# Spacing out the embedding gathers of a fused recommendation kernel: POOL issues four chunks, then waits for mixed units

## The chip, the cores and the metric

The kernel runs on the 8 cores of one Trainium2 chip, each with its own 64 of 512 samples; the cores exchange nothing. The metric is device time in microseconds (us) of the slowest core, from one launch. In the profile PE is TensorE (PEld its weight loads), DVE VectorE, ACT ScalarE, POOL GpSimd, and SPq the queue of SyncE, which issues DMAs.

## What is computed

For each sample, 39 rows of 32 numbers are looked up in 39 tables. Three layers follow, each of which multiplies the looked-up fields with the hidden rows of the layer before, element by element, and mixes all the products with a weight. A small tower of three matrix products ends it.

```python
e = stack([tbl_f[ids[:, f]] for f in range(39)], axis=1)      # 512 x 39 x 32
hidden = e
for i in range(3):
    z = einsum('bmd,bnd->bmnd', e, hidden).reshape(B, -1, D)
    cur = relu(einsum('bcd,co->bod', z, W[i]) + b[i])          # 200 channels
    if i < 2:
        hidden, direct = cur[:, :100], cur[:, 100:]
    else:
        direct = cur
    finals.append(direct)
z = sum(concatenate(finals, axis=1), axis=-1)
h = relu(concatenate([z, dense_ctx], axis=1) @ W_top1 + b_top1)
y = relu(h @ W_top2 + b_top2) @ W_top3
```

## The kernel before

A core works on its 64 samples in 8 chunks of 8 samples. A pass is one layer of one chunk. All eight passes of layer 0 come first (LEAD is CHUNKS), then the eight of layer 1, then the eight of layer 2. A pass is cut into units: a unit is the set of products that DVE makes with one instruction, at most 7 tiles. Layer 0 has one unit in a pass, but the first two passes (and the last of all) are HALVED, so that units 1 and 2 belong to chunk 0, units 3 and 4 to chunk 1, and unit 5 to chunk 2. Layers 1 and 2 have five units in a pass.

Each unit goes through four steps. DVE multiplies (z, L582). ACT rounds the product to a short form (z_hi, L443), DVE takes the rest (z_lo, L596), and PE multiplies both with the split weights into PSUM (mix, L662); its last matmul raises units_mixed by 1. DVE makes the product of unit k+1 ahead of the rest of unit k. At the end of a pass ACT and DVE add two halves of the result (copied, L450 and L602), PE turns it (L677), and ACT adds the bias and stores the hidden rows to DRAM (L454, L476).

The looked-up rows come in three steps, and each is issued by an engine that runs its instructions in order:

- POOL issues 24 indirect DMAs (L421), three for each chunk, into the tile gathered, which has a place for every chunk. It waits for the ids and for nothing else.
- SP stores a chunk's rows into x_rows in DRAM (store_x, L288; L303 for chunk 0), twice over, for the pairs read past the end. store_x waits for the three gathers of its chunk.
- SP loads the pairs of a chunk (load_pairs: x_own L314, pairs L322). It waits until the chunk's stores have landed. The pairs have five slots, so from chunk 5 on it also waits for the products of the chunk five before.

The order of SP's queue is written out by hand: the store of chunk c+2 stands between the loads of chunk c and those of chunk c+1.

```python
store_x(0)
load_pairs(0)
store_x(1)
for c in range(1, CHUNKS - 1):
    if c == 1:
        store_x(2)
    load_pairs(c)
    if c + 2 < CHUNKS:
        store_x(c + 2)
load_raw(sp, FIRST_PIECE[1])
load_pairs(CHUNKS - 1)
```

Behind the last pairs come the first loads of layer 1: its weights (L263), fields (L342) and hidden (L332). The first product of layer 1 waits for fields and hidden.

Of the kernel before, what the change touches and what calls it, by code (L numbers as in the profile page):

```python
# [61 lines left out]
REPEATED_GATHERS = -(-(TURNS * PARTNER_TILES - 1) // GATHER_FIELDS)  # L62
X_ROWS = FIELDS + REPEATED_GATHERS * GATHER_FIELDS
assert X_ROWS >= max(groups * fields for groups, fields in zip(GROUPS, FIELD_TILES))

LAYERS = 3
TILES_OF = [PARTNER_TILES, sum(GRID_TILES), sum(GRID_TILES)]
# [83 lines left out]
def tower(nc, table, context_t, ids, identity, w0, w0_mirror, w1, w2, biases,  # L151
          w_top1, b_top1, w_top2, b_top2, w_top3, out):

    with ExitStack() as whole:
# [3 lines left out]
        def sem(name):  # L158
            return whole.enter_context(nc.semaphore(name))
# [71 lines left out]
        units_mixed = sem("units_mixed")  # L231
# [33 lines left out]
        def load_mirror(engine, n):  # L265
            _, first, count = PIECES[n]
            engine.dma_start(mirror[0:PAIR_ROWS, first:first + count], w0_mirror[:, first:first + count]
                             ).then_inc(mirror_loaded[n], 16)
# [141 lines left out]
        @block.gpsimd  # L410
        def _(pool):
            pool.wait_ge(ids_loaded, 16)

            pool.tensor_tensor(table_rows[0:GATHER], all_ids[0:GATHER, 0:CHUNKS, :],
                               all_ids[0:GATHER, CHUNKS:CHUNKS + 1, :].to_broadcast([GATHER, CHUNKS, GATHERS]),
                               ALU.add).then_inc(table_rows_made, 1)
            pool.wait_ge(table_rows_made, 1)

            def gather(c):
                for q in range(GATHERS):  # L420
                    pool.indirect_dma_start(  # L421
                        out=gathered[0:GATHER, c, q, :], out_offset=None, in_=table,
                        in_offset=bass.IndirectOffsetOnAxis(ap=table_rows[0:GATHER, c, q:q + 1].bitcast(U32), axis=0),
                    ).then_inc(gathered_chunk[c] if c else gathered_first[q], 16)

            for c in range(CHUNKS):
                gather(c)

        @block.scalar
# [109 lines left out]
        def _(dve):  # L539
            def fold(n):  # L540
                _, first, count = PIECES[n]
                dve.wait_ge(raw_loaded[n], 16)
                dve.wait_ge(mirror_loaded[n], 16)
                dve.tensor_tensor(piece_raw(n), piece_raw(n), mirror[0:PAIR_ROWS, first:first + count], ALU.add  # L544
                                  ).then_inc(w0_folded, 1)
# [6 lines left out]
            def wait_inputs(k):  # L552
                p, _, _ = UNITS[k]
                layer, c = PASSES[p]
                n = k - FIRST_UNIT[p]
                if layer == 0:
                    slot = c % PAIR_SLOTS

                    dve.wait_ge(pairs_loaded[slot][n], 16 * (c // PAIR_SLOTS + 1) * (2 if n == 0 else 1))
                elif n in PARTS:  # L560
                    g = GRID_PASSES.index(p)
                    part = PARTS[n]
                    dve.wait_ge(grid_loaded[g % GRID_SLOTS][part], 16 * PART_DMAS[part] * (g // GRID_SLOTS + 1))
# [226 lines left out]
```

## Time and profile before

| | |
|---|---|
| median of 3 runs | 404.81 us (404.6 to 405.02) |
| profiled execution, its own time | 404.72 us |
| its cores, first to last instruction | 397.3 to 402.9 us, core 3 the slowest |
| busy on core 3: PE, DVE, ACT, POOL | 356.1, 342.4, 217.8, 27.2 us |
| POOL's gathers on core 3 | 24, mean 1114 ns, first 4.71 us, last 36.67 us |

A span is what one core's instructions cover; the device time holds a little more. A line of a timeline gives start and duration of an instruction in us, its engine, the line of the code, the operation, out<-in by the program's names, shapes and count, and in brackets the idle time of the engine before it with what ended it. A gather's duration on POOL is the writing of its descriptors; when its data landed is seen from whoever waits for it.

### The profile page before, as it was taken

Reading aid. Unit: us, or ns where it says so; the run is one execution under the profiler, and the core shown is the slowest. Engines: PE = TensorE matmul, PEld = TensorE weight load, DVE = VectorE, ACT = ScalarE, POOL = GpSimd, SP = SyncE. Lnnn points to the kernel's source line nnn. Section 1 sums busy time; section 2 is a strip of 40 time slices with the busy share of each in tenths; the row PEclk is TensorE's granted clock in tenths of the full one; section 3 lists DMA queues with packets and bytes.
Section 4 is the critical chain, followed back from the end, with each engine's and each line's share of the span. In section 5 each row is a group of like instructions: output and inputs, shape, how many; then the busy total and the mean of one; then the engine's idle time right before and its main releaser. Section 6 shows DMA issues by size and latency. Waiting matters only on the chain.

```text
span 402.9 us, 5888 instructions; the slowest of 8 cores (397.3 to 402.9 us)
## 1 busy us (share of the span) xinstructions
PE 356.1 (88%) x2356; PEld 351.6 (87%) x2356; DVE 342.4 (85%) x234; ACT 217.8 (54%) x510; POOL 27.2 (7%) x29
## 2 busy tenths in 40 slices
PE   0065898688999999999999999999999999999982
PEld 0055898587999999999999999999999999999982
DVE  0332998799999999999999999999999999999620
ACT  1110557282666384747474656567675756666510
POOL 4786000000000000000000000000000000000000
PEclk9996699899999999999999999999999999999975
DMA  5477799997939786767767294986647382900000
GB/s 142 118 150 172 212 239 248 235 214 210 235 94 222 195 213 174 181 159 183 186 147 209 74 219 120 235 226 164 174 99 196 76 219 75 228 22 0 2 0 0
DMA packets 24067, 63.12 MB, mean 157 GB/s; under 512 B 7399, under 2 KB 12939, under 8 KB 23937
## 3 DMA queue, kind: packets, MB, share of 16 engines
q1 hardware_dynamic: 20725, 59.70, 57.8%
q10 hardware_dynamic: 2548, 2.74, 2.3%
q0 software_dynamic: 768, 0.32, 1.2%
q8 instruction: 18, 0.29, 0.3%
q14 instruction: 8, 0.07, 0.1%
HBM read 60.58 MB, written 2.17 MB: 156 GB/s over the span
## 4 chain that ended last, share of the span: by engine, by line
PE 72%; DMA 10%; DVE 7%; issue 4%; POOL 3%; SPq 3%; ACT 0%; DVEq 0%
PE mix L662 68%; DMA hidden<-hidden_rows 4%; DMA x_rows<-gathered 4%; POOL gathered L421 3%; DVE z_lo L596 3%; PE mix L677 2%; DVE z L582 1%; DVE w_split L549 1%; DMA gathered<-table,table_rows 1%; PE mix L708 1%; SPq L314 1%; DMA all_ids<-ids 1%; SPq L322 1%; SPq L288 1%; PE mix L684 0%
## 5 line engine op out<-in xcount | busy, mean ns | idle before, releaser
L662 PE MATMUL mix<-w_split,z_hi 126*128 126x400 f32 (+2 forms) x1104 | 223.8, 352 | 22.4 <-ACT z_hi L443 21.2
L662 PEld LDWEIGHTS mix<-w_split,z_hi 126*128 126x128 f32 (+2 forms) x1104 | 199.6, 192 | 22.9 <-issue 21.2
L443 ACT ACTIVATE z_hi<-z 126x1792 fp32r<-126x1792 f32 (+5 forms) x91 | 136.6, 1502 | 110.3 <-DVE z L582 94.8
L596 DVE TENSOR_TENSOR z_lo<-z,z_hi 126x1792 fp32r<-126x1792 f32 (+5 forms) x91 | 161.0, 1770 | 0.2 <-ACT z_hi L443 0.2
L662 PEld LDWEIGHTS mix<-w_split,z_lo 126*128 126x128 f32 (+2 forms) x1104 | 140.0, 196 | 13.8 <-DVE z_lo L596 9.6
L582 DVE TENSOR_TENSOR z<-fields,hidden 126x1792 f32<-126x1792 f32 (+3 forms) x81 | 144.7, 1787 | 8.3 <-PE mix L662 5.3
L662 PE MATMUL mix<-w_split,z_lo 126*128 126x200 f32 (+2 forms) x1104 | 141.5, 279 | 10.5 <-DVE z_lo L596 6.8
L488 ACT ACTIVATE mix<-mix,bias 100x32 f32<-100x32 f32 x176 | 45.0, 257 | 0.0
L450 ACT ACTIVATE copied<-mix 128x400 f32<-128x400 f32 x24 | 12.1, 505 | 45.3 <-PE mix L662 28.5
L488 ACT ACTIVATION_READ_ACCUMULATOR mix<-mix,bias 100x1 f32 x176 | 36.2, 206 | 0.0
L582 DVE TENSOR_TENSOR z<-pairs,x_own 117x1792 f32<-117x1792 f32 (+2 forms) x10 | 16.5, 1652 | 13.4 <-DMA pairs<-x_rows 13.4
L421 POOL DMA_INDIRECT gathered<-table,table_rows x24 | 26.7, 1114 | 6.5 <-issue 6.2
L602 DVE TENSOR_TENSOR copied<-mix,copied 128x400 f32<-128x400 f32 x24 | 13.6, 569 | 13.2 <-ACT copied L450 13.2
L677 PE MATMUL mix<-ident,copied 128*100 128x128 f32 x96 | 15.4, 285 | 5.9 <-DVE copied L602 5.9
L436 ACT ACTIVATE w_split<-w_raw 126x1400 fp32r<-126x1400 f32 (+4 forms) x12 | 13.9, 1155 | 9.3 <-issue 6.0
L549 DVE TENSOR_TENSOR w_split<-w_raw,w_split 126x1400 fp32r<-126x1400 f32 (+4 forms) x12 | 16.2, 1351 | 1.7 <-issue 0.9
L677 PEld LDWEIGHTS mix<-ident,copied 128*100 128x100 f32 x96 | 10.6, 133 | 6.2 <-issue 5.3
L454 ACT ACTIVATE activated<-mix,bias 100x256 f32<-100x256 f32 (+1 forms) x26 | 10.9, 456 | 1.3 <-PE mix L677 1.3
L544 DVE TENSOR_TENSOR w_raw<-w_raw,mirror 117x800 f32<-117x800 f32 (+1 forms) x2 | 1.8, 886 | 8.5 <-DMA mirror<-w_mirror 8.5
L708 PE MATMUL mix<-t,top 128*128 128x64 f32 x16 | 3.6, 421 | 0.0
L708 PEld LDWEIGHTS mix<-t,top 128*128 128x128 f32 x16 | 3.5, 333 | 0.0
L436 ACT ACT_TABLE_LOAD x1 | 1.3, 1283 | 4.0 <-issue 4.0
(21 smaller groups left out, 19.5 us busy)
## 6 DMA issues: line engine op xcount, KB each, us to landing
fields<-x_rows SPq DMA_DIRECT2D x16, 882.0 KB
fields<-x_rows SPq DMA_DIRECT2D x16, 756.0 KB
fields<-x_rows SPq DMA_DIRECT2D x16, 640.0 KB, 12.7
pairs<-x_rows SPq DMA_DIRECT2D x6, 819.0 KB
hidden<-hidden_rows SPq DMA_DIRECT2D x16, 252.0 KB
w_raw<-w SPq DMA_DIRECT2D x4, 689.1 KB
w_raw<-w SPq DMA_DIRECT2D x4, 590.6 KB
hidden<-hidden_rows SPq DMA_DIRECT2D x16, 128.0 KB, 11.0
```

Of the source, the lines that this page charges most:

```text
L421: pool.indirect_dma_start(out=gathered[0:GATHER, c, q, :], out_offset=None, in_=table, in_offset=bass.IndirectOffsetOnAxis(ap=table_rows[0 ...
L436: act.activation(piece_half(n, HI), piece_raw(n), ACT.Copy).then_inc(w_hi_made[n], 1)
L443: act.activation(z_hi[k % Z_SLOTS][area(k)], z[k % Z_SLOTS][area(k)], ACT.Copy).then_inc(hi_made, 1)
L450: act.activation(copied[:], mix[p % BANK_SLOTS][:, :, 0:MIX], ACT.Copy).then_inc(passes_copied, 1)
L488: last = act.activation(place, place, ACT.Relu, bias=bias[0:HIDDEN, layer, half:half + 1], accum_out=mixed[0:HIDDEN, part, CHUNK_BATCH * c ...
L549: dve.tensor_tensor(piece_half(n, LO), piece_raw(n), piece_half(n, HI).bitcast(F32), ALU.subtract).then_inc(w_lo_made[n], 1)
L582: dve.tensor_tensor(z[k % Z_SLOTS][rows, tiles], many, one.unsqueeze(1).to_broadcast([rows.stop, tiles.stop, CHUNK]), ALU.mult).then_inc(p ...
L596: dve.tensor_tensor(z_lo[k % Z_SLOTS][area(k)], z[k % Z_SLOTS][area(k)], z_hi[k % Z_SLOTS][area(k)].bitcast(F32), ALU.subtract).then_inc(l ...
L602: dve.tensor_tensor(copied[:], mix[p % BANK_SLOTS][:, :, MIX:2 * MIX], copied[:], ALU.add).then_inc(totals_made, 1)
L662: mm = pe.matmul(place[:, b, 0:len(halves) * MIX], part[k % Z_SLOTS][rows, i, P * b:P * (b + 1)], w[layer][rows, halves[0]:halves[-1] + 1, ...
L677: last = pe.transpose(turned(p)[:, b, P * half:P * (half + 1)], copied[:, b, HIDDEN * half:HIDDEN * (half + 1)], ident[:])
L708: mm = pe.matmul(t2_mix[h], top2[:, k, P * h:P * (h + 1)], t1[:, k], start=(k == 0), stop=(k == TOP1 // P - 1))
```

## The change

POOL issues the gathers of chunks 0 to 3 as before. Ahead of the gathers of chunk 4 it waits until 1 unit of layer 0 has been mixed by PE, ahead of those of chunk 5 until 2 have, and so on to 4 for chunk 7. Nothing else is touched.

```diff
+GATHERED_AHEAD = 3
 ...
             for c in range(CHUNKS):
+                if c > GATHERED_AHEAD:
+
+                    pool.wait_ge(units_mixed, c - GATHERED_AHEAD)
                 gather(c)
```

## Rows read from the trace of the kernel before

**Rows 1.** Timeline of core 3, DVE: the first product of layer 1.

```profile
73.21 2.03 DVE L582 TENSOR_TENSOR z<-fields,hidden 126x1792 f32<-126x1792 f32 x1 [2.38 <-DMA hidden<-hidden_rows]
```

**Rows 2.** Timeline of core 3, PE: the last turn.

```profile
385.56 0.65 PE L677 MATMUL mix<-ident,copied 128*100 128x128 f32 x4 [0.79 <-DVE copied L602]
```

**Rows 3.** Timeline of core 4, DVE: the first product of layer 1.

```profile
68.44 2.03 DVE L582 TENSOR_TENSOR z<-fields,hidden 126x1792 f32<-126x1792 f32 x1 [1.77 <-DMA hidden<-hidden_rows]
```

**Rows 4.** Timeline of core 4, PE: the last turn.

```profile
380.77 0.64 PE L677 MATMUL mix<-ident,copied 128*100 128x128 f32 x4 [0.79 <-DVE copied L602]
```

**Rows 5.** Chain of waits of core 5: start us, us, what.

```profile
36.58 8.74 DMA gathered<-table,table_rows
45.70 3.85 DMA x_rows<-gathered
52.93 19.38 DMA hidden<-hidden_rows
```

**Rows 6.** SP queue's waits on core 5, 0 to 100 us: total, times, longest.

```profile
SPq L288 <- DMA gathered<-table,table_rows: 12.0, 5, 5.3
```

**Rows 7.** Timeline of core 3, SP queue.

```profile
26.27 0.79 SPq L322 DMA_DIRECT2D pairs<-x_rows  x1
31.34 0.83 SPq L288 DMA_DIRECT2D x_rows<-gathered  x2
...
44.34 1.10 SPq L288 DMA_DIRECT2D x_rows<-gathered  x2
```

**Rows 8.** Timeline of core 3, POOL: gathers of chunks 4 to 7.

```profile
22.03 1.19 POOL L421 DMA_INDIRECT gathered<-table,table_rows  x1 [0.27 <-issue]
...
24.74 0.98 POOL L421 DMA_INDIRECT gathered<-table,table_rows  x1 [0.27 <-issue]
25.99 0.98 POOL L421 DMA_INDIRECT gathered<-table,table_rows  x1 [0.27 <-issue]
...
29.74 1.17 POOL L421 DMA_INDIRECT gathered<-table,table_rows  x1 [0.27 <-issue]
...
34.17 0.98 POOL L421 DMA_INDIRECT gathered<-table,table_rows  x1 [0.27 <-issue]
```

**Rows 9.** Stretches of core 3: busy us of each engine, PE clock, DMA share, GB/s.

```profile
33.00:37.00 4.00, 3.85 (x15) 3.65 (x14) 0.00 (x0) 0.00 (x0) 3.19 (x4) 0.55 0.67 78
...
44.00:47.00 3.00, 3.00 (x13) 2.82 (x12) 3.00 (x3) 2.58 (x4) 0.00 (x0) 0.53 0.58 111
```

**Rows 10.** Timeline of core 3, PE: the ends of units 1 to 4.

```profile
24.05 1.86 PE L662 MATMUL mix<-w_split,z_lo 117*128 117x200 f32 x8
...
30.98 1.60 PE L662 MATMUL mix<-w_split,z_lo 117*128 117x200 f32 x6 [3.68 <-issue]
...
35.09 1.76 PE L662 MATMUL mix<-w_split,z_lo 117*128 117x200 f32 x8
...
44.84 1.44 PE L662 MATMUL mix<-w_split,z_lo 117*128 117x200 f32 x6
```

**Rows 11.** Chain of waits of core 3: the last gather of chunk 3.

```profile
20.01 4.32 DMA gathered<-table,table_rows
```

**Rows 12.** Timeline of core 5, PE: the ends of units 3 and 4.

```profile
36.25 1.65 PE L662 MATMUL mix<-w_split,z_lo 117*128 117x200 f32 x8
...
39.27 0.81 PE L662 MATMUL mix<-w_split,z_lo 117*128 117x200 f32 x6
```

**Rows 13.** Timeline of core 5, POOL: the last two gathers.

```profile
35.33 0.98 POOL L421 DMA_INDIRECT gathered<-table,table_rows  x1 [0.27 <-issue]
36.58 2.02 POOL L421 DMA_INDIRECT gathered<-table,table_rows  x1 [0.27 <-issue]
```

**Rows 14.** The page's first line.

```profile
span 402.9 us, 5888 instructions; the slowest of 8 cores (397.3 to 402.9 us)
```

**Rows 15.** Timeline of core 3, ACT: the copy of pass 0.

```profile
40.72 0.50 ACT L450 ACTIVATE copied<-mix 128x400 f32<-128x400 f32 x1 [9.57 <-remote]
```

**Rows 16.** The page's DMA queues: packets, MB, share of 16 engines.

```profile
q0 software_dynamic: 768, 0.32, 1.2%
```

## The prediction

> **What bounds the kernel now.** I read the spans of the cores, then the chain of waits, then the timelines of DVE, PE, POOL and the SP queue over the first 75 us, where PE is not yet busy throughout.
>
> The end of the program hangs on one event, the first product of layer 1. On core 3, the slowest, it starts at 73.21 us, released by the load of hidden [rows 1], and the last turn on PE starts at 385.56 [rows 2]: 312.35 us later. On core 4 it starts at 68.44 [rows 3] and the last turn at 380.77 [rows 4]: 312.33 us later. Behind that event everything is as long on one core as on the other, so a microsecond that layer 1 starts late is a microsecond at the end.
>
> What is ahead of it? On core 5 the chain of waits runs through POOL's gathers down to the very last one: it starts at 36.58 and lands 8.74 us later, at 45.32; the store into x_rows follows and lands 3.85 us after its issue; then the hidden load lands 19.38 us after its issue, and layer 1 starts [rows 5]. So on this core the gather of chunk 7 already sets the end. The list of waits of its SP queue says the same: 12.0 us of waiting for gathers at L288, the longest 5.3 [rows 6]. On core 3 the chain leaves the gathers after chunk 3, but there too SP stands idle for one: the load of pairs 2 has been issued by 26.27 + 0.79 = 27.06, and the store of chunk 4 starts only at 31.34 [rows 7], when its gathers, the last of them started at 24.74 [rows 8], have landed. SP is one queue in order. store_x(4) stands ahead of load_pairs(3), so a late gather holds back loads that do not need it. The DMA engines show it: on core 3 they move 78 GB/s between 33 and 37 us and 111 between 44 and 47, at busy shares of 0.67 and 0.58 [rows 9].
>
> **The change, part by part.** Nothing is removed, the 24 gathers and their sizes stay. Four waits are added on POOL, ahead of chunks 4, 5, 6 and 7, for 1, 2, 3 and 4 mixed units. Passes 0 and 1 are halved, so these units are the two halves of chunk 0 and the two of chunk 1. Behind a waiting POOL stand only its other gathers; who waits for them is SP, and behind SP's wait stand the pair loads, layer 1's weights, fields and hidden. The wait instruction itself I cost at nothing, as POOL would be idle otherwise; its length is the cost.
>
> Do the waits bind? On core 3 the four units end at 24.05 + 1.86 = 25.91, 30.98 + 1.60 = 32.58, 35.09 + 1.76 = 36.85 and 44.84 + 1.44 = 46.28 [rows 10], and POOL now starts the four chunks at 22.03, 25.99, 29.74 and 34.17 [rows 8]. So they start 3.9, 6.6, 7.1 and 12.1 us later. All four bind; that the change does nothing is excluded. The units themselves are not held up by it, since unit 4 needs the pairs of chunks 0 to 2 at most and SP issues those ahead of store_x(4): no circle.
>
> What does a late start cost at the landing? The gathers of a chunk start 1.25 us apart (24.74 to 25.99) [rows 8], so the third starts 2.5 us after the release. From there to the landing the trace gives two ends: 4.32 us for chunk 3 on core 3, while the DMA engines were little used [rows 11], and 8.74 us for chunk 7 on core 5 [rows 5]. A chunk is thus there 6.8 to 11.2 us after its release.
>
> Sum for core 5, which has no disturbed step. Units 3 and 4 end at 36.25 + 1.65 = 37.90 and 39.27 + 0.81 = 40.08 [rows 12]. Chunk 6 is released at 37.90 and keeps POOL for 3 x 1.25 us, to 41.65; only then can chunk 7 start, its own wait being over. Its third gather starts at 41.65 + 2.5 = 44.15 and lands at 48.5 to 52.9, against 45.32 now: 3.2 to 7.6 us later. Chunk 6 by the same sum is there at 44.7 at the earliest, so the pair loads ahead are late too and cannot give the time back. From store_x(7) on nothing has slack: x_own of chunk 7 waits for it, and fields and hidden stand behind in the queue.
>
> Between the two ends I take 4.5 us. The loads will be spread out, so a landing should be nearer to 4.32 than to 8.74; against that, the moved gathers fall where DVE works without a pause. The row that shows what this does is the gather at 36.58 on core 5, which lasted 2.02 us across DVE's products where the one at 35.33 lasted 0.98 [rows 13]: up to 1.04 us more for each, or 3.1 us for a chunk. The SBUF page of the Trainium skill (SBUF — State Buffer, section "Who interferes with whom") says that a DVE instruction with two SBUF inputs contends with GpSimd's reads but infers that descriptor generation is not held up by it. By that page each moved gather would stay at 0.98 us, and the sum would be that of the lower end. This trace speaks against the inference, with 2.02 us.
>
> The profiled execution took 404.72 us, its slowest core 402.9 [rows 14]; the median of the runs is 404.81. Forecast: 404.8 + 4.5 = **409.3 us**, with 408.0 to 412.4 as this case's own range.
>
> **The rivals.**
>
> *A late release.* On core 3 ACT's copy of pass 0 was released at 40.72, after 9.57 us of idling [rows 15], though the unit it waits for had ended at 32.58 by PE's records; unit 4 then ended at 46.28 and not near 40. Now nothing depends on it. With the change chunk 7 would start at 46.28, its last gather at 48.78, and land at 53.1 to 57.5, against a store at 44.34 now [rows 7]: 8.8 us or more, so from 413.6 up. For it: the time is that of the slowest of eight cores. Against: on core 5 the same step waited for nothing unusual. It decides when unit 4 ends more than some 4 us late on a single core.
>
> *The delay is swallowed.* At busy shares of 0.67 and 0.58 [rows 9] the DMA engines leave 4 x 0.33 + 3 x 0.42 = 2.6 us unused. If the later loads run through these gaps and the landing takes 4.32 us, 3.2 - 2.6 = 0.6 us remain: 405.4, which is no change. Against: these gaps come from waits of the same kind, and the change adds to them.
>
> *Faster.* The gathers of chunks 4 to 7 now run beside the loads of chunks 1 and 2, on which the first units wait. The software queue's packets took 1.2% of 16 engines' span [rows 16], 0.012 x 402.9 = 4.8 us of all engines, half of it for these four chunks. If that is what makes chunk 1 late, the first pairs land up to 2.4 us earlier, the releases with them, and the gathers then find the engines free: down to 402.4. It decides where the landing falls by more than the release is moved, that is, from 8.74 by over 5.1 us. Of rules, the DMA page of the Trainium skill (DMA: Bandwidth & Descriptors, "Queues, rings and completion order") speaks for this one: each engine takes turns between queues packet by packet, so a gather's packet holds up the load next to it. No row shows a load held up so, and 4.32 us at quiet engines is no such fall; I give it little.
>
> **How the numbers follow.** Chances: the forecast 0.66, the late release 0.16, swallowed 0.10, faster 0.08. A change of 0.2%, 0.8 us here, is about what a measurement of this kernel can tell from none. So faster 0.08, same 0.10, slower 0.82. The range leaves out the faster case and the upper part of the late release, beyond 414.0, and takes in the swallowed one from 404.5: 404.5 to 414.0.
>
> **What would show it.** POOL's gathers of chunks 4 to 7 should start when units 1 to 4 end, at about 26, 32, 36 and 40 us (step 1). SP should stand idle ahead of store_x(4), (5), (6) and (7), for a sum well over the 12.0 us of core 5, and pairs 3 be issued 2 to 4 us later (step 2). Gathers that fall on DVE's work should last up to 2 us (step 3). Layer 1's first product should start near 75 to 78 us on the slowest core, and the distance from it to the last turn should stay at 312.3 us (step 4). The prediction is wrong if the first product of layer 1 starts no later than now although the gathers do: then SP's order was not what held the loads.

## The result, and the profile after

The changed kernel takes 409.97 us (median of 6 runs, 409.01 to 411.57) against 404.71 us for the kernel before beside it (402.72 to 405.02). The medians differ by 5.3 us; the ratio of the compared runs is 1.0162, with a 95% interval of 1.0129 to 1.0195, which is 5.2 to 7.9 us. It is slower, and 409.3 was forecast. The profiled execution took 411.57 us:

```profile
span 409.7 us, 5888 instructions; the slowest of 8 cores (400.0 to 409.7 us)
```

Core 3 is the slowest again. Its first product of layer 1 (DVE's timeline) and its last turn (PE's timeline), which answer to [rows 1, 2]:

```profile
78.52 2.03 DVE L588 TENSOR_TENSOR z<-fields,hidden 126x1792 f32<-126x1792 f32 x1 [1.28 <-DMA hidden<-hidden_rows]
...
393.14 0.64 PE L683 MATMUL mix<-ident,copied 128*100 128x128 f32 x4 [0.79 <-DVE copied L608]
```

The same on core 4, answering to [rows 3, 4]:

```profile
72.09 2.02 DVE L588 TENSOR_TENSOR z<-fields,hidden 126x1792 f32<-126x1792 f32 x1 [1.30 <-DMA hidden<-hidden_rows]
...
384.44 0.65 PE L683 MATMUL mix<-ident,copied 128*100 128x128 f32 x4 [0.79 <-DVE copied L608]
```

Layer 1 starts 5.31 us later on core 3 and 3.65 on core 4. From there to the last turn it takes 312.35 us on core 4 (312.33 before), but 314.62 on core 3 (312.35 before). So the 7.58 us by which core 3's last turn is late are 5.31 ahead of layer 1 and 2.27 behind its start.

The cores differ behind the last turn too: from its start to the end of the span it is 14.8 to 18.0 us over the eight cores before, and 15.1 to 17.6 after. The 16 matmuls of L708 there took 1.95 us on core 1 before, at a granted clock of 1.00 (2.4 GHz), and 3.62 on core 3, at 0.50 (1.2 GHz); on core 3 PE had been busy for 2.14 of the 3.00 us from 385 on, before the clock fell. So which core ends last hangs on this tail as well as on layer 1. Between layer 1 and the last turn the lower clock of the changed kernel cost nothing: on core 1 its mean over the execution fell from 0.969 to 0.947, and the distance from layer 1 to the last turn was 312.58 us before and 312.36 after.

The gathers themselves, POOL's timeline of core 3, answering to [rows 8]:

```profile
27.98 0.98 POOL L424 DMA_INDIRECT gathered<-table,table_rows  x1 [8.05 <-PE mix L668]
...
33.64 0.98 POOL L424 DMA_INDIRECT gathered<-table,table_rows  x1 [1.97 <-PE mix L668]
34.90 2.39 POOL L424 DMA_INDIRECT gathered<-table,table_rows  x1 [0.27 <-issue]
37.55 0.98 POOL L424 DMA_INDIRECT gathered<-table,table_rows  x1 [0.27 <-issue]
38.80 0.98 POOL L424 DMA_INDIRECT gathered<-table,table_rows  x1 [0.27 <-issue]
...
42.55 0.98 POOL L424 DMA_INDIRECT gathered<-table,table_rows  x1 [0.27 <-issue]
...
45.06 2.66 POOL L424 DMA_INDIRECT gathered<-table,table_rows  x1 [0.27 <-issue]
```

The bracket is the idle time ahead of an instruction. On this core two waits made POOL idle, those ahead of chunk 4 (8.05 us) and chunk 5 (1.97). From 33.64 on it issues nine gathers back to back: chunk 6 (38.80) and chunk 7 (42.55) start when POOL is done with the ones ahead, since units 3 and 4 had ended by then, at 37.70 and 39.87. PE's timeline shows the last matmuls of units 1 to 4, which the waits name; it answers to [rows 10]. Units 1 and 2 end at 27.68 and 33.34:

```profile
26.05 1.63 PE L668 MATMUL mix<-w_split,z_lo 117*128 117x200 f32 x8
...
31.74 1.60 PE L668 MATMUL mix<-w_split,z_lo 117*128 117x200 f32 x6 [2.95 <-DVE z_lo L602]
...
35.86 1.84 PE L668 MATMUL mix<-w_split,z_lo 117*128 117x200 f32 x8
...
39.06 0.81 PE L668 MATMUL mix<-w_split,z_lo 117*128 117x200 f32 x6
```

Chunk 7's wait kept POOL idle on none of the eight cores: unit 4 had ended 1.9 to 4.2 us before chunk 7 started. Unit 4 ends at 39.87 on core 3 and ended at 46.28 before. ACT's copy of pass 0, which waited until 40.72 before [rows 15], is at 33.38.

What became of it behind POOL shows in the chain of waits of core 5, answering to [rows 5]:

```profile
45.18 6.20 DMA gathered<-table,table_rows
51.76 6.87 DMA x_rows<-gathered
61.90 15.31 DMA hidden<-hidden_rows
```

The last gather starts 8.6 us later and lands at 51.38, 6.06 later than 45.32. The store lands after 6.87 us instead of 3.85, so at 58.63, 9.08 later than before. The hidden load lands after 15.31 instead of 19.38, at 77.21, 4.90 later. On core 3 the chain, which left the gathers after chunk 3 before [rows 11], now also runs through the last one, and then through a weight piece:

```profile
45.06 8.45 DMA gathered<-table,table_rows
53.89 4.44 DMA x_rows<-gathered
...
63.51 24.03 DMA w_raw<-w
```

That piece is where most of the 2.27 us behind layer 1's start arise. It landed at 87.54, and ACT, which rounds it, waited 5.28 us for it (ACT's timeline of core 3):

```profile
87.56 1.37 ACT L442 ACTIVATE w_split<-w_raw 126x1400 fp32r<-126x1400 f32 x1 [5.28 <-DMA w_raw<-w]
```

This is 9.04 us behind the first product of layer 1. Before, the same rounding was 6.91 us behind it (73.21), 2.13 less, as ACT's timeline of core 3 in the kernel before shows:

```profile
80.12 1.37 ACT L436 ACTIVATE w_split<-w_raw 126x1400 fp32r<-126x1400 f32 x1 [3.15 <-DMA w_raw<-w]
```

SP's queue on core 3, answering to [rows 7]; the three stores are those of chunks 4, 5 and 7:

```profile
27.64 0.79 SPq L325 DMA_DIRECT2D pairs<-x_rows  x1
34.53 0.83 SPq L291 DMA_DIRECT2D x_rows<-gathered  x2
...
36.27 0.79 SPq L325 DMA_DIRECT2D pairs<-x_rows  x1
45.01 0.83 SPq L291 DMA_DIRECT2D x_rows<-gathered  x2
...
53.52 0.84 SPq L291 DMA_DIRECT2D x_rows<-gathered  x2
```

Between 28.43 and 34.53, and again between 37.06 and 45.01, SP issues nothing. The stretches of [rows 9] show the DMA engines short of work: shares of 0.19 and 0.25 where they were 0.67 and 0.58 (columns as there).

```profile
33.00:37.00 4.00, 4.00 (x16) 3.97 (x16) 3.77 (x4) 1.78 (x3) 3.09 (x2) 0.50 0.19 38
...
44.00:47.00 3.00, 0.00 (x0) 0.00 (x0) 2.16 (x2) 0.10 (x1) 2.73 (x2) 0.56 0.25 45
```

The same columns for the whole stretch from 25 us to the first product of layer 1, core 3 before and then after:

```profile
25.00:73.21 48.21, 38.16 (x223) 36.93 (x222) 31.83 (x27) 21.08 (x27) 10.23 (x10) 0.86 0.86 220
...
25.00:78.52 53.52, 40.47 (x224) 38.85 (x224) 32.02 (x26) 21.40 (x27) 15.07 (x12) 0.82 0.73 202
```

A share of 0.86 in 48.21 us is 41.5 us busy and 6.7 idle; 0.73 in 53.52 is 39.1 busy and 14.5 idle. In the median core the engines are busy for 39.8 us before and 38.2 after, and idle for 6.0 and 12.0. They have about as much to move as before; the delay is time in which they stood idle. Behind the last store there is little room to make it up, as the share there was already 0.94 (50 us to layer 1, before) and is 0.91 (54 us to layer 1, after).

The list of waits answering to [rows 6] gives 6.7 us for gathers on core 5, less than the 12.0 before, and 21.6 on core 3 (total, times, longest). The total of one core doesn't tell which wait sets the end.

```profile
SPq L291 <- DMA gathered<-table,table_rows: 21.6, 4, 7.9
```

Not every core is hit alike. On core 6 the last gather of chunk 5 started at 32.95, ahead of the load of pairs 3 (34.83), and its store went out at 35.66, 2.71 us later. On core 3 that gather started at 37.55, behind that load (36.27), and its store went out 7.46 us later. Cores 2, 4 and 6 are of the first kind, with layer 1 at 72.0 to 72.5 us; the other five have it at 74.4 to 78.5. In a second profiled execution of the same kernel (e11, below) all eight stored chunk 5 late, at 38.7 to 44.2, and two of them still had layer 1 at 72.9 and 73.0. So a late chunk 5 alone does not make a core late.

### The profile page after: what moved, and what is told of

Its sections match the earlier page's. It is cut to its first block, busy times and chain, and to the rows that moved or that the text cites. A ratio compares the mean times of both kernels' runs of the same rounds, so it can differ in the third digit from the quotient of the medians.

```text
span 409.7 us, 5888 instructions; the slowest of 8 cores (400.0 to 409.7 us)
## 1 busy us (share of the span) xinstructions
PE 359.5 (88%) x2356; PEld 355.4 (87%) x2356; DVE 342.6 (84%) x234; ACT 218.2 (53%) x510; POOL 28.0 (7%) x29
## 4 chain that ended last, share of the span: by engine, by line
PE 76%; DMA 13%; POOL 4%; issue 2%; SPq 2%; DVE 1%; ACT 0%; POOLq 0%; ACTq 0%; DVEq 0%
PE mix L668 72%; DMA w_raw<-w 6%; POOL gathered L424 4%; DMA gathered<-table,table_rows 4%; PE mix L683 2%; DMA pairs<-x_rows 1%; DMA x_rows<-gathered 1%; PE mix L714 1%; DMA all_ids<-ids 1%; PE mix L690 0%; SPq L317 0%; SPq L345 0%; PE top_mix L690 0%; POOLq L157 0%; SPq L291 0%
## 5 line engine op out<-in xcount | busy, mean ns | idle before, releaser
L668 PEld LDWEIGHTS mix<-w_split,z_lo 126*128 126x128 f32 (+2 forms) x1104 | 142.1, 199 | 18.8 <-DVE z_lo L602 18.6
L668 PE MATMUL mix<-w_split,z_lo 126*128 126x200 f32 (+2 forms) x1104 | 143.4, 281 | 15.8 <-DVE z_lo L602 15.8
L555 DVE TENSOR_TENSOR w_split<-w_raw,w_split 126x1400 fp32r<-126x1400 f32 (+4 forms) x12 | 16.2, 1350 | 1.7 <-ACT w_split L442 1.7
L460 ACT ACTIVATE activated<-mix,bias 100x256 f32<-100x256 f32 (+1 forms) x26 | 10.9, 457 | 1.5 <-PE mix L683 1.3
```

Source lines behind the costliest of these rows:

```text
L555: dve.tensor_tensor(piece_half(n, LO), piece_raw(n), piece_half(n, HI).bitcast(F32), ALU.subtract).then_inc(w_lo_made[n], 1)
L668: mm = pe.matmul(place[:, b, 0:len(halves) * MIX], part[k % Z_SLOTS][rows, i, P * b:P * (b + 1)], w[layer][rows, halves[0]:halves[-1] + 1, ...
```

## The experiments

The first theory was the prediction's: each wait makes its own chunk late, and what SP has queued behind that chunk's store is late with it, so the parts add up. The rival was that a single path counts: the last gather, its store, the last pairs, the first loads of layer 1. In the table "last gather" is the start of the last gather and "DMA idle" the time from 25 us to layer 1's first product in which the DMA engines were idle, worked out as above (medians of eight cores); "layer 1" is the start of its first product on the latest core; all three are from one profiled execution. The last column is ratio minus one times the median of before on that chip, which was 402.23 to 404.71 us.

| kernel | last gather | DMA idle | layer 1 | ratio (95%) | us |
|---|---|---|---|---|---|
| before | 37.1 | 6.0 | 73.2 | | |
| the change | 44.8 | 12.0 | 78.5 | 1.0162 (1.0129 to 1.0195) | +6.6 |
| e1, wait of chunk 7 alone | 41.7 | 9.8 | 77.0 | 1.0140 (1.0098 to 1.0182) | +5.7 |
| e2, wait of chunk 4 alone | 43.1 | 10.2 | 80.3 | 1.0126 (1.0081 to 1.0171) | +5.1 |
| e3, store right ahead of its loads | 45.6 | 16.2 | 82.7 | 1.0284 (1.0248 to 1.0319) | +11.5 |
| e4, five chunks at once | 41.9 | 8.7 | 75.6 | 1.0067 (1.0042 to 1.0092) | +2.7 |
| e5, layer 1's loads ahead | 43.8 | 10.5 | 81.4 | 1.0251 (1.0211 to 1.0291) | +10.1 |
| e6, the same on before | 37.4 | 6.0 | 75.2 | 1.0091 (1.0054 to 1.0127) | +3.7 |
| e7, four chunks not gathered | none | 5.9 | 69.3 | 0.9952 (0.9923 to 0.9981) | -1.9 |
| e8, chunk 7 alone, 3 units | 40.3 | 8.9 | 77.2 | 1.0121 (1.0077 to 1.0164) | +4.9 |
| e9, chunk 7 alone, 6 units | 55.6 | 18.3 | 85.8 | 1.0353 (1.0308 to 1.0398) | +14.2 |
| e10, last store first, on before | 37.3 | 8.2 | 75.1 | 1.0073 (1.0046 to 1.0099) | +2.9 |
| e11, the change again | 43.8 | 12.3 | 80.1 | 1.0185 (1.0139 to 1.0231) | +7.5 |
| e12, three chunks at once | 58.9 | 23.7 | 91.3 | 1.0434 (1.0392 to 1.0477) | +17.5 |

Read down the columns: what layer 1 starts later than 73.2 is within 2.0 us of the time lost, in every row. (All three columns of e1 leave out its core 7, whose layer 1 started at 84.07 us, 7 us behind the next.)

The column "DMA idle" fits the losses better than either theory. The engines are busy for 37.8 to 40.0 us of that stretch in the median core of every kernel but e5, e6 and e7 (40.6, 41.1, 36.6), and move 10.6 to 10.9 MB in it (11.5, 11.6, 10.5 in those three). What differs is how long they stand idle, and outside e5, e6 and e7 the rise of that time over 6.0 is within 2.0 us of the time lost. No run changes the idle time alone, so this is a reading of one profile for each kernel and not a test.

The expectations count from some 404.7 us for the kernel before. Taken as differences from that, e1 to e6 lost more than either of their theories allowed, e3 and e5 by some 6 and 4 us, and e8 lost 4.9, as its rival had it, where the path allowed 2.8. The path of the last gather gives the direction at these doses, and not the size.

**One wait alone: e1 and e2.**

```diff
-                if c > GATHERED_AHEAD:
+                if c == CHUNKS - 1:                # e1
+                if c == GATHERED_AHEAD + 1:        # e2
```

> Only the last wait is kept: chunk 7's gathers wait for 4 mixed units, chunks 4 to 6 go as before the change. The last gather should start near 41 us (37.1 in the median core before, 44.8 after the change). Theory 1 (each late gather holds up the loads behind it in SP's queue, chunk by chunk): the pairs of chunks 3 to 5 are as early as before, the engines have their bytes to move meanwhile, and about a third of the loss of 5.3 us appears: 405.5 to 407.0 us. Theory 2 (only the landing of the last gather counts): 4 of the 7.7 us by which the last gather moved, so about half of the loss or more: 407.4 to 408.5 us.

> Only the first wait is kept: chunk 4's gathers wait for 1 mixed unit, and the rest follow back to back, 3.75 us a chunk. Chunk 4 starts near 26 us as after the change, the last gather near 41 to 42. Theory 1: the store of chunk 4 is as late as after the change (34 us in the median core), but chunk 5 lands ahead of the load of pairs 3 and its store comes at 38 and not at 42; 406.5 to 408 us. Theory 2: by the last gather's start, 407.5 to 408.5 us.

Either wait by itself costs nearly what all four cost: 1.40% and 1.26%, together 2.66%, against 1.62%, and the intervals of all three overlap. The parts don't add up, and the first theory falls in that form. Core 3 of e1 (POOL's timeline, then SP's queue with pairs 3 and the store of chunk 7):

```profile
39.18 0.98 POOL L424 DMA_INDIRECT gathered<-table,table_rows  x1 [5.65 <-PE mix L668]
...
41.68 1.83 POOL L424 DMA_INDIRECT gathered<-table,table_rows  x1 [0.27 <-issue]
```

```profile
32.50 0.79 SPq L325 DMA_DIRECT2D pairs<-x_rows  x1
...
48.95 0.84 SPq L291 DMA_DIRECT2D x_rows<-gathered  x2
```

Pairs 3 go out at 32.50, earlier than the 36.27 of the changed kernel and the 33.08 of the kernel before, yet the store of the last chunk only at 48.95, behind gathers that start at 39.18 to 41.68. Being early with the middle chunks gave back less than the intervals can tell; the engines' idle time says 2.2 us of the 6.0. In e2, core 5's chain of waits shows the other side: one wait ahead of chunk 4 pushes the whole row of gathers, and the last one is nearly as late as in the changed kernel (45.18).

```profile
44.62 8.10 DMA gathered<-table,table_rows
```

**The order of SP's queue: e3.** The changed kernel, with the store of a chunk right ahead of its own loads, so that pairs 3 don't stand behind chunk 4's gathers.

```diff
-                if c + 2 < CHUNKS:
-                    store_x(c + 2)
+                if c == 1:
+                    store_x(3)
+                if c > 2:
+                    store_x(c + 1)
```

> The changed kernel with one more edit: SP issues the pairs of chunk 3 ahead of the store of chunk 4, and so on, each store right ahead of the loads of its own chunk. The gathers are released as after the change. Theory 1: pairs 3 are issued near 28 us and not at 36, pairs 4 near 39 and not at 43 to 46; half of the loss comes back, 406.5 to 408 us. Theory 2: the last gather lands as late as after the change, so 409.5 to 410.5 us.

SP's queue on core 6: pairs 3, then store and x_own of chunk 7.

```profile
30.03 0.78 SPq L325 DMA_DIRECT2D pairs<-x_rows  x1
...
58.14 1.01 SPq L291 DMA_DIRECT2D x_rows<-gathered  x2
...
65.14 0.82 SPq L317 DMA_DIRECT2D x_own<-x_rows  x1
```

Pairs 3 now go out early (30.03), and the kernel is worse still, 1.0284: each chunk's loads wait for a store that was issued just ahead (58.14 to 65.14), where the old order has other loads in between. Neither theory had foreseen that. The new order did not take the idling away but added to it: the DMA engines are idle for 16.2 us in the median core, against 12.0 in the changed kernel. So e3 does not show what early loads would be worth by themselves.

**Layer 1's loads ahead of the late stores: e5 on the changed kernel, e6 on the one before.** Two weight pieces and the first fields are issued behind pairs 3, 4 and 5; the same three calls behind the loop are gone.

```diff
                 load_pairs(c)
+                if c in (3, 4):
+                    load_raw(sp, FIRST_PIECE[1] + c - 3)
+                if c == 5:
+                    load_fields(0, 0, 0, UNIT, 0)
```

> The changed kernel, all four waits kept; SP issues layer 1's first two weight pieces behind the pairs of chunks 3 and 4 and its first fields behind the pairs of chunk 5, all ahead of the store of the chunk that is waited for. Theory 2 as it now stands (the last chunk's gathers land late, and what costs is that its pairs and layer 1's first loads stand in SP's queue behind its store): the loads fill the time in which SP waits, and half of the loss or more comes back, 403 to 407 us. Rival (the bytes or the last chunk's own pairs are the bound, not the queue's order): 409 to 411 us.

> The kernel before, with the same move of layer 1's first loads and no waits. Theory 2: before the change SP waited for gathers too, only less long, so 1 to 3 us are to be had: 401.5 to 403.5 us. Rival: the moved 2.1 MB push the pairs of chunks 4 to 6 back, 404.5 to 407 us.

Both lose, 2.51% and 0.91%. If the late queue behind store_x(7) were only a matter of issue times, e5 should have gained on the changed kernel. Core 1 of e5, in SP's queue the store and x_own of chunk 7, in the chain of waits what lies between, and in DVE's timeline the first product of layer 1:

```profile
52.94 1.66 SPq L291 DMA_DIRECT2D x_rows<-gathered  x2
...
65.04 0.78 SPq L317 DMA_DIRECT2D x_own<-x_rows  x1
```

```profile
53.62 11.36 DMA x_rows<-gathered
```

```profile
81.38 2.02 DVE L589 TENSOR_TENSOR z<-fields,hidden 126x1792 f32<-126x1792 f32 x1
```

The store takes 11.36 us to land, with more bytes put ahead of it, against 4.44 and 6.87 in the changed kernel. The first product of layer 1 names no wait, and so it is on all eight cores of e5 and of e6: DVE comes to it straight from layer 0, whose pairs are now what is late. Moving layer 1's loads forward left the engines idle for 10.5 us (e5, 12.0 in the changed kernel) and 6.0 (e6, as before), and put 0.8 to 0.9 MB more ahead of layer 1's start.

**Less and more of the wait: e4, e8, e9, e12.** GATHERED_AHEAD is 4 in e4 and 2 in e12; in e8 and e9 chunk 7 alone waits, for 3 and 6 units.

```diff
+                if c == CHUNKS - 1:
+                    pool.wait_ge(units_mixed, 3)     # e8; 6 in e9
```

> The change with five chunks at once: chunk 5 waits for 1 unit, chunk 6 for 2, chunk 7 for 3. Units 1 to 3 end near 26, 31.5 and 36 us, and before the change these chunks start at 25.5, 29.5 and 34: 0.5, 2 and 2 us late. Theory 1: 405 to 406 us, store of chunk 4 at 30 us as before. Theory 2: the last gather starts some 2 us later, 406 to 406.5 us. If taking gathers off the DMA engines helped the first loads, this one should keep that help at little cost and be under 404.7 us.

> Only chunk 7's gathers wait, for 3 mixed units and not for 4. The third unit ends at 35 to 38 us, POOL comes to chunk 7 at 34.2: a release 1 to 3 us late against 3 to 7 with 4 units. Theory 2 (the time follows the last gather's landing): 405.5 to 407.5 us, between the kernel before and the run with 4 units. If any wait ahead of the last chunk cost the same, 409 to 410.

> Only chunk 7's gathers wait, for 6 mixed units. The sixth unit ends near 51 us where the pairs are not held up, so the last gather starts near 54 and lands near 59.5, 15 us later than before. Theory 2: layer 1 starts about 25 us behind the store of chunk 7, at 84 us, and the time is 416 to 420 us. Theory 1 (each late chunk adds its part, and the engines use the time for the other loads): under 412 us.

> The change with three chunks at once: chunk 3 waits for 1 unit, chunk 4 for 2, and so on to 5 for chunk 7. The fifth unit ends at 48 to 52 us after the change, so the last gather starts near 53 to 55, 8 to 10 us later than with four at once. Theory 2: the time rises by about the same less a few us in which the queue runs empty, ratio to the kernel before 1.03 to 1.04, that is 417 to 421 us. If the loss were due to the release of chunk 4 alone: ratio near 1.02 to 1.025.

The long waits tell most. With the last gather 18.5 us later (e9) the loss is 14.2 us, with 21.9 (e12) it is 17.5: about 0.8 us for a microsecond. The engines' idle time rose by 12.3 and 17.7 us, which is nearer to the loss. On core 7 of e9 POOL waited 12.96 us ahead of chunk 7; in its chain of waits the last gather follows:

```profile
54.53 2.71 DMA gathered<-table,table_rows
```

Its last gather landed 2.71 us after its start. In between, at 50 to 60 us, the DMA engines had a share of 0.11:

```profile
50.00:60.00 10.00, 7.12 (x45) 6.45 (x43) 3.89 (x3) 3.29 (x5) 4.98 (x3) 1.00 0.11 21
```

The small doses are not in order by the last gather's median: e8 (40.3) lost 4.9 us and e4 (41.9) 2.7. By the latest core's layer 1 they are, with 77.2 and 75.6. Their idle times, 8.9 and 8.7 us, are alike. At this size one late core decides, and a single profile cannot say why it was that one.

**How much the gathers cost before: e7.**

```diff
-            for c in range(CHUNKS):
+            for c in range(CHUNKS // 2):
                 gather(c)
 ...
```

The lines left out make the stores of chunks 4 to 7 take the rows of chunks 0 to 3 and wait for those.

> The kernel before without the gathers of chunks 4 to 7: their stores take the rows gathered for chunks 0 to 3, so 12 of 24 gathers are left out of the computation. It shows what the gathers cost before the change. Theory 2 (the last chunk's gathers set the end already before the change): SP finds every row there, the store of chunk 7 comes some 3 to 5 us earlier, and the time is 1 to 4 us lower, ratio 0.990 to 0.997. If the loads' bytes were the bound before the change: ratio 0.998 to 1.002.

It gains 0.48%, 1.9 us. That is about what the gathers of chunks 4 to 7 cost the kernel before, by coming late and by standing in the way of loads together. The DMA engines are as idle as before (5.9 against 6.0 us) and busy for 3.2 us less, which speaks for the second. On core 4 (SP's queue and DVE's timeline) the store of chunk 7 goes out at 40.17 and layer 1 starts at 69.32:

```profile
40.17 1.03 SPq L288 DMA_DIRECT2D x_rows<-gathered  x2
```

```profile
69.32 2.03 DVE L582 TENSOR_TENSOR z<-fields,hidden 126x1792 f32<-126x1792 f32 x1 [1.64 <-DMA hidden<-hidden_rows]
```

**The last store alone: e10.** On the kernel before, store_x(7) is moved ahead of load_pairs(5).

```diff
+                if c == CHUNKS - 3:
+                    store_x(CHUNKS - 1)
                 load_pairs(c)
-                if c + 2 < CHUNKS:
+                if c + 2 < CHUNKS - 1:
```

> The kernel before, with the store of chunk 7 ahead of the pairs of chunk 5 in SP's queue. All gathers and loads as before. Theory 2 in its sharper form (the chain that counts is last gather, last store, its landing, last pairs): the store's small rows no longer stand behind 0.9 MB of pairs, x_own of chunk 7 is issued 2 to 4 us earlier; the pairs of chunk 5 are up to 4 us late on cores where the last gather lands late. Ratio 0.992 to 1.002. If early pairs count as much as the last store: 1.003 to 1.010.

Slower by 0.73%. On core 3 (SP's queue, then DVE's timeline) x_own of chunk 7 goes out at 49.43, 2.97 us earlier than the 52.40 before, but x_own of chunk 5 at 44.63, 1.99 later than 42.64; DVE waits 4.42 us for pairs, and layer 1 starts at 75.10 instead of 73.21.

```profile
44.63 0.82 SPq L314 DMA_DIRECT2D x_own<-x_rows  x1
...
49.43 0.82 SPq L314 DMA_DIRECT2D x_own<-x_rows  x1
```

```profile
53.81 2.03 DVE L584 TENSOR_TENSOR z<-pairs,x_own 117x1792 f32<-117x1792 f32 x1 [4.42 <-DMA pairs<-x_rows]
...
75.10 2.03 DVE L584 TENSOR_TENSOR z<-fields,hidden 126x1792 f32<-126x1792 f32 x1 [1.70 <-DMA hidden<-hidden_rows]
```

The chains of waits of core 3, before and then in e10, show the load that released layer 1:

```profile
55.61 17.58 DMA hidden<-hidden_rows
...
52.69 22.39 DMA hidden<-hidden_rows
```

So the path in its sharpest form, the store of chunk 7 by itself, falls too. The hidden load was issued 2.92 us earlier and landed 1.89 later. The earlier place in the queue bought nothing by itself; the engines stood idle longer ahead of layer 1, 8.2 us against 6.0 in the median core.

**The change again: e11**, beside e7, e10 and e12.

> The changed kernel once more, so that it stands beside the others on one chip: ratio 1.013 to 1.020 as first measured, layer 1's first product 4 to 6 us later than before in the median core.

1.0185, its interval overlapping that of the first time. No kernel but e7, which leaves gathers out, was faster than the one before.

## Why the prediction was right, and where a step missed

**That it would be slower, and by how much.** Right in the direction and in the steps that lead to it: the gathers late, SP and the DMA engines idle, layer 1 late. The term was 4.5 us and came out at 5.3 by the medians and 6.6 by the ratio (7.5 in e11), so it was sized low. On core 5, for which it was worked out, it fits: the third gather of chunk 7 was put at 44.15 and started at 45.18, its landing at 48.5 to 52.9 and was at 51.38, and hidden, which releases layer 1, landed 4.90 us later. Two terms that the sum didn't have nearly cancelled on that core, 3.02 us more in the store's landing and 4.07 less in hidden's, so part of the fit is luck. What the sum left out besides is what the slowest core adds. It also priced the landing of one gather, where the runs point to the idle time of the DMA engines. The lower end of that landing, 4.32 us, was read as one beside little traffic; the share between 20.00 and 24.35 on core 3 was 0.46, and at 0.11 it is 2.71 (e9).

**"All four bind."** Missed. Two of the four made POOL idle on core 3 (8.05 and 1.97 us), chunks 6 and 7 waited for POOL itself, and the last wait bound on no core. The prediction saw that backlog for chunk 7 on core 5, but took units 3 and 4 at their old ends on core 3 (36.85 and 46.28). e2 agrees with this reading: one wait ahead of chunk 4 suffices to make the last gather late.

**Step 1**, starts at about 26, 32, 36 and 40 us: 27.98, 33.64, 38.80 and 42.55 on core 3. The direction held; the last two are late by the missed step.

**Step 2**, SP idle ahead of the stores, with a sum over 12.0 us, and pairs 3 2 to 4 us later: on core 3 21.6 us, and pairs 3 at 36.27 instead of 33.1, as put. On core 5 the list gives 6.7, so the sum as a sign failed there. That the held-up pair loads ahead count with the rest is not settled. In e1 they went out as early as before, and the time gained by it is within the intervals; e3 sent pairs 3 out earlier and idled more elsewhere; in e10 loads that came still later did cost.

**Step 3**, gathers up to 2 us long beside DVE's work: 2.39 and 2.66 on core 3, more than put. The SBUF page of the Trainium skill (SBUF — State Buffer, "Who interferes with whom") infers that writing descriptors isn't held up by such DVE instructions; these rows, like [rows 13], speak against that here.

**Step 4**, layer 1 at 75 to 78 us on the slowest core and a distance that stays at 312.3: 78.52, just beyond, and the distance held on seven cores (312.3 to 312.6) but not on the slowest, where it was 314.62. The prediction took everything behind layer 1's first product as fixed, the tail behind the last turn too, which differs by up to 3.2 us between cores. The third weight piece, issued behind the same late queue, came after DVE and PE had work for it.

**The rivals.** *A late release* needs unit 4 over 4 us late on some core: it ended at 39.87 on core 3, 6.41 earlier than before, so the step that had been late there did not recur, and the release was not what set the last gather. The change seems to have taken that step away. In the six kernels in which POOL issues chunks 4 to 6 without a wait (before, e1, e6, e8, e9, e10), ACT's copy of pass 0 starts over 2 us behind the end of unit 2 on 15 of 48 cores; in the other eight it is at most 0.50 us behind it on all 64. What makes the copy late is open. Core 1 of e8 shows what the rival feared: the copy at 35.45, unit 3 at 39.57, the last gather at 43.83, and layer 1 at 77.24, the latest of that execution. So e1 and e8, where it struck two and four cores, may also pay for late releases that the full change avoids. *Swallowed* is excluded by the interval. *Faster* asked for relief of the first loads: unit 1 on core 3 ended at 27.68 instead of 25.91, and e7, in which half of the gathers are gone, gains 1.9 us in all, less than the 2.4 that the rival allowed. Part of its mechanism is there, though: the landing of the last gather takes 2.71 us at a DMA share of 0.11, and 6.20 and 8.45 on cores 5 and 3 of the changed kernel, at shares of 0.61 and 0.48. The Trainium skill's rule (DMA: Bandwidth & Descriptors, "Queues, rings and completion order"), that an engine takes turns between queues packet by packet, agrees in direction with the landings under load being longer, though not in order of the share; no run shows the packets themselves.

Three things stay open. Whether the idle time of the DMA engines is the cause or goes along with it, no run tells by itself. That the split between cores 2, 4, 6 and the rest comes from chunk 5's gather starting ahead of or behind the load of pairs 3 is read from two profiles; no run isolates it. And the order of e4 and e8 is within what one core's scatter can do.

## What to carry to other kernels

A prefetch that nothing waits for yet isn't spare: before making it wait, follow its last piece through each DMA that depends on it to the work that sets the end, and count the time in which the DMA engines will stand idle for it. Ahead of a stretch in which they are busy nearly throughout, that time doesn't come back. A row of waits on one in-order engine doesn't cost the sum of its parts; here the first long one made the last moot. And filling an idle queue is not free either: loads put ahead of the small store and the pairs that DVE needed next cost more than the idling that they filled.

## What the runs showed of the hardware

- Most gathers keep POOL for 0.98 us, with 0.27 between two; beside DVE's work some took longer, 3.37 on cores 2 and 4 of e9. The one of 2.39 us on core 3 after the change ended at 34.90 + 2.39 = 37.29, which is when the second DVE instruction in a row ended, 36.34 + 0.95 = 37.29 (DVE's timeline of that core). The next one took 0.98 with DVE idle.

```profile
34.41 2.02 DVE L588 TENSOR_TENSOR z<-pairs,x_own 117x1792 f32<-117x1792 f32 x1
36.34 0.95 DVE L602 TENSOR_TENSOR z_lo<-z,z_hi 117x768 fp32r<-117x768 f32 x1
```

- From the start of the last gather to its landing took 2.27 to 2.71 us over the eight cores of e9, at a DMA share of 0.11 on core 7, against 5.03 to 8.45 in the changed kernel.
- The two stores of chunk 7 landed after 3.85 us before [rows 5], after 4.44 and 6.87 in the changed kernel, and after 11.36 with layer 1's first weights and fields ahead of them in SP's queue (e5).
- The eight cores, with the same program, lay further apart once the waits hung on their own progress: the store of chunk 7 went out at 42.6 to 45.3 us over the eight cores before, and at 46.4 to 53.5 after.
